# Packed high and low parts and full-width side and top matmuls in a convolution block

## The edit

The ring of loaded patches `d` goes from five slots to three. The high and low parts of a channel are written into buffers of their own, `y_high` (three slots) and `y_low` (two), without the patch rows that only the border matmuls use, and with the even columns of patches ahead of the odd ones (the host orders the patches so). Before, the low part was written over `d`. Each large matmul then reads 256 words in one run, where it read 16 runs of 16 words. The side matmul takes weights of 68 columns from a padded buffer that GpSimd fills for two channels at a time (40 before), the top matmul 96 columns (48 before). What a load waits for changes with it.

```diff
-    D_RING, H_RING = 5, 3
+    D_RING, H_RING, L_RING = 3, 3, 2
...
-        y_high = sb("y_high", [128, H_RING, 2, NPATCH], F32R)
+        y_high = sb("y_high", [128, H_RING, 2, OWN], F32R)
+        y_low = sb("y_low", [128, L_RING, 2, OWN], F32R)
...
+        side_pad = sb("side_pad", [128, 2, P8 + 4 * (WIDE - P8)])
...
+        def own_patches(t):
+            return view(d[:, t % D_RING], 0, [[NPATCH, 2], [NR, NM], [1, NT]])
+        def split(y, slot):
+            return y[:, slot].rearrange("p s (m r) -> p s m r", r=NT)
...
             def load(t):
-                wait(sp, prod[1], t - D_RING + 1)
+                wait(sp, low_set, t - D_RING + 1)
+                wait(sp, small_in, t - D_RING + 1)
...
-                parts = (y_high[:, t % H_RING, s], d[:, t % D_RING, s].bitcast(F32R))
+                parts = (y_high[:, t % H_RING, s], y_low[:, t % L_RING, s])
...
-                        pe.matmul(out[:, j * NT:(j + NJ - 1) * NT].rearrange("p (j r) -> p j r", r=NT), mat[mk][:, t // 2 % 2, start:start + 128],
-                                  view(parts[yk], (2 * j + q - 2) * NR, [[2 * NR, NJ - 1], [1, NT]]),
+                        pe.matmul(out[:, j * NT:(j + NJ - 1) * NT], mat[mk][:, t // 2 % 2, start:start + 128],
+                                  parts[yk][:, q % 2 * (NJ - 1) * NT:(q % 2 + 1) * (NJ - 1) * NT],
...
-                pe.matmul(view(out[0:SIDE], 0, [[(NJ - 1) * NT, 2], [1, NT]]), m_side[:, 2 * (t % CHUNK) + s],
+                at = (2 * (t % 2) + s) * (WIDE - P8)
+                pe.matmul(view(out[0:WIDE], 0, [[(NJ - 1) * NT, 2], [1, NT]]), side_pad[:, t // 2 % 2, at:at + WIDE],
...
-                return pe.matmul(ps[0:NTOP, TOP[s], at:at + NM], m_top[:, 2 * (t % CHUNK) + s], d_top[:, t % SMALL_RING, s], start=True, stop=True)
+                return pe.matmul(ps[0:2 * NTOP, TOP[s], at:at + NM], m_tops[:, slot:slot + 2], d_top[:, t % SMALL_RING, s], start=True, stop=True)
...
+                pe.wait_ge(small_in, t + 1)
...
-                act.copy(y_high[:, t % H_RING, :, 0:USED], d[:, t % D_RING, :, 0:USED]).then_inc(high_set, 1)
+                act.copy(split(y_high, t % H_RING), own_patches(t)).then_inc(high_set, 1)
...
             def low(t):
                 v.wait_ge(high_set, t + 1)
-                v.wait_ge(small_in, t + 1)
-                own = d[:, t % D_RING, :, 0:USED]
-                v.tensor_tensor(own.bitcast(F32R), own, y_high[:, t % H_RING, :, 0:USED].bitcast(F32), ALU.subtract).then_inc(low_set, 1)
+                wait(v, prod[1], t - L_RING + 1)
+                v.tensor_tensor(split(y_low, t % L_RING), own_patches(t), split(y_high, t % H_RING).bitcast(F32), ALU.subtract).then_inc(low_set, 1)
...
+                if t % 2 == 0:
+                    wait(pool, prod[1], t - 2)
+                    at = 2 * (t % CHUNK)
+                    pool.tensor_copy(view(side_pad[:, t // 2 % 2], P8, [[WIDE - P8, 4], [1, NSIDE]]), m_side[:, at:at + 4]).then_inc(side_set, 1)
...
-                pool.tensor_copy(d_top[64:128, k, :, 0:NM - 1], own[64:128, :, NR - 1:NR * (NM - 1):NR])
+                first = lambda m: NR * m - 1
+                pool.tensor_copy(d_top[64:128, k, :, 0:NM // 2], own[64:128, :, first(NM // 2):first(NM):NR])
+                pool.tensor_copy(d_top[64:128, k, :, NM // 2:NM - 1], own[64:128, :, first(1):first(NM // 2):NR])
```

More of the change, by code:

```diff
@@ L36 @@
 SIDE = P8 + NSIDE
+WIDE = 68
 PIECE = 4
@@ L39 @@
 CHUNK = 96
+COLUMNS = tuple(range(0, NM, 2)) + tuple(range(1, NM, 2))
+OWN = NM * NT
 KEPT = TILES - NT
@@ L380, in stage_conv @@
     MAT = (4 * ROW + LEAD) * P8
-    USED = NPATCH - 1
     with ExitStack() as ctx:
@@ L388, in stage_conv @@
         d = sb("d", [128, D_RING, 2, NPATCH])
-        y_high = sb("y_high", [128, H_RING, 2, NPATCH], F32R)
+        y_high = sb("y_high", [128, H_RING, 2, OWN], F32R)
+        y_low = sb("y_low", [128, L_RING, 2, OWN], F32R)
         d_top = sb("d_top", [128, SMALL_RING, 2, NM])
         m_row = sb("m_row", [128, 2 * CHUNK, NROW])
-        m_side = sb("m_side", [128, 2 * CHUNK, SIDE])
-        m_top = sb("m_top", [128, 2 * CHUNK, NTOP])
+        m_side = sb("m_side", [128, 2 * CHUNK, NSIDE])
+        m_tops = sb("m_top", [128, 2 * CHUNK + 1, NTOP])
+        m_top = m_tops[:, 0:2 * CHUNK]
+        side_pad = sb("side_pad", [128, 2, P8 + 4 * (WIDE - P8)])
         mat = [sb(f"mat{k}", [128, 2, MAT], F32R) for k in ("_high", "_low")]
@@ L408, in stage_conv @@
         side_in, small_in, top_done = sem("side_in"), sem("small_in"), sem("top_done")
+        side_set = sem("side_set")
         prod = [sem("prod_x1"), sem("prod_x2")]
@@ L413, in stage_conv @@
         top_out = sem("top_out")
-        CLEARS = 3
+        CLEARS = 4
         block = ctx.enter_context(nc.Block())
@@ L420, in keep_piece @@
             eng.wait_ge(made_ps, n + 1)
-            for store, first, size, at in ((m_row, 0, NROW, 0), (m_side, NROW, NSIDE, P8), (m_top, NROW + NSIDE, NTOP, 0)):
+            for store, first, size in ((m_row, 0, NROW), (m_side, NROW, NSIDE), (m_top, NROW + NSIDE, NTOP)):
                 if first <= k * PIECE < first + size:
-                    own_at = k * PIECE - first + at
+                    own_at = k * PIECE - first
                     out = store[:, :, own_at:own_at + PIECE]
             copy(out, view(ps[:], n % MAKE_RING * 1024, [[1, 2 * CHUNK], [256, PIECE]])).then_inc(made[n % 2], 1)
+        def own_patches(t):
+            return view(d[:, t % D_RING], 0, [[NPATCH, 2], [NR, NM], [1, NT]])
+        def split(y, slot):
+            return y[:, slot].rearrange("p s (m r) -> p s m r", r=NT)
         def own_rows(p):
@@ L511, in side @@
                 out = ps[:, OUT[s] + t % O_RING, 0:TILES]
-                pe.matmul(view(out[0:SIDE], 0, [[(NJ - 1) * NT, 2], [1, NT]]), m_side[:, 2 * (t % CHUNK) + s],
+                at = (2 * (t % 2) + s) * (WIDE - P8)
+                pe.matmul(view(out[0:WIDE], 0, [[(NJ - 1) * NT, 2], [1, NT]]), side_pad[:, t // 2 % 2, at:at + WIDE],
                           d_side[:, t % SMALL_RING, s], start=False, stop=True, skip_group_check=True).then_inc(prod[s], 1)
             def top(t, s):
-                at = t % TOPS * NM
-                return pe.matmul(ps[0:NTOP, TOP[s], at:at + NM], m_top[:, 2 * (t % CHUNK) + s], d_top[:, t % SMALL_RING, s], start=True, stop=True)
+                at, slot = t % TOPS * NM, 2 * (t % CHUNK) + s
+                return pe.matmul(ps[0:2 * NTOP, TOP[s], at:at + NM], m_tops[:, slot:slot + 2], d_top[:, t % SMALL_RING, s], start=True, stop=True)
             for t in range(HID):
@@ L532, in _ @@
                 tiles(t, 1)
+                pe.wait_ge(side_set, t // 2 + 1)
                 side(t, 0)
@@ L614, in _ @@
                 pool.memset(mat[k][:].bitcast(F32), 0.0).then_inc(clear, 1)
-            pool.memset(m_side[:, :, 0:P8], 0.0).then_inc(clear, 1)
+            pool.memset(side_pad[:], 0.0).then_inc(clear, 1)
+            pool.memset(m_tops[:, 2 * CHUNK], 0.0).then_inc(clear, 1)
+            pool.wait_ge(clear, CLEARS)
             for t in range(HID):
                 if t % CHUNK == 0:
-                    pool.wait_ge(made_ps, (t // CHUNK + 1) * PIECES)
+                    pool.wait_ge(made[0], (t // CHUNK + 1) * PIECES // 2)
+                    pool.wait_ge(made[1], (t // CHUNK + 1) * PIECES // 2)
+                if t % 2 == 0:
+                    wait(pool, prod[1], t - 2)
+                    at = 2 * (t % CHUNK)
+                    pool.tensor_copy(view(side_pad[:, t // 2 % 2], P8, [[WIDE - P8, 4], [1, NSIDE]]), m_side[:, at:at + 4]).then_inc(side_set, 1)
                 pool.wait_ge(d_in[t % D_RING], 32 * (t // D_RING + 1))
@@ L820, in tile_order @@
     tiles = np.concatenate([tiles[:, :OFF, :, :-1], tiles[:, OFF:, :, 1:]], 1).reshape(DIM, -1)
-    right = wide[:, :OFF, 16:].reshape(DIM, OFF, NM, P8).transpose(0, 1, 3, 2).reshape(DIM, -1)
+    right = wide[:, :OFF, 16:].reshape(DIM, OFF, NM, P8).transpose(0, 1, 3, 2)[..., COLUMNS].reshape(DIM, -1)
     corner = np.concatenate([img[:, :, W - 5:], img[:, :, :OFF]], 2)
@@ L834, in image_order @@
     top = out[:, 128 * KEPT:].reshape(DIM, 2, OFF, P8, NM)
-    rows = top[:, 0].transpose(0, 1, 3, 2).reshape(DIM, OFF, W)
+    rows = top[:, 0][..., np.argsort(COLUMNS)].transpose(0, 1, 3, 2).reshape(DIM, OFF, W)
     rows = np.concatenate([rows[:, :, :W - P8], top[:, 1, :, :, NM - 1]], 2)
@@ L847, in core_arrays @@
         filt = filt[..., -np.arange(P8) % P8, :]
-    patches = img[:, :NR * P8].reshape(DIM, NR, P8, NM, P8).transpose(3, 1, 2, 4, 0)
+    patches = img[:, :NR * P8].reshape(DIM, NR, P8, NM, P8).transpose(3, 1, 2, 4, 0)[list(COLUMNS)]
     dw = w_dw.reshape(2, HID, 9).transpose(0, 2, 1)
```

## The computation

```python
# x: (4, 96, 256, 256) f32; w_in: 96 -> 384, w_out: 192 -> 96
x0 = group_norm(x)
y  = einsum('oc,bchw->bohw', w_in, x0)
y  = irfft2(rfft2(8x8 patches of y) * fft_filt)
x1, x2 = split(dwconv3x3(y, w_dw))
g  = gelu(relu(dwconv3x3(x1, w_dw3))) * relu(dwconv5x5(x2, w_dw5))
return x + einsum('oc,bchw->bohw', w_out, g)
```

## The kernel as it stood

| what | value |
|---|---|
| time, median of 3 | 1241.24 us (1238.69 to 1250.82) |
| the profiled execution's own time | 1242.3 us |
| its span, slowest core | 1240.8 us (cores 1225.8 to 1240.8) |
| busy, share of the span: PE, DVE, ACT, POOL | 88%, 53%, 47%, 18% |
| from 800 to 900 us (inside the channel loop): PE, DVE, ACT, POOL busy | 100.00, 66.39, 53.06, 32.97 us |
| the same stretch: granted clock, DMA share, GB/s | 1.00, 0.90, 228 |

### One profiled run, no edit

One profiled execution on the slowest core, in us unless ns is written; L12 is line 12 of the kernel. 1 busy time (PEld: TensorE's weight loads), 2 busy tenths in 40 slices (PEclk: granted clock), 3 DMA queues, 4 the chain that ended last, 5 costly groups with the idle time before them and its releaser, 6 DMA issues. The chain is left out here.

```text
span 1240.8 us, 24970 instructions; the slowest of 8 cores (1225.8 to 1240.8 us)
## 1 busy us (share of the span) xinstructions
PE 1093.4 (88%) x7744; PEld 952.6 (77%) x7744; DVE 655.4 (53%) x826; ACT 577.1 (47%) x778; POOL 225.3 (18%) x805
## 2 busy tenths in 40 slices
PE   4765899994998999999997998999999999578787
PEld 4765899994898999999996997999999998122222
DVE  3566677761236666666664335666666665122222
ACT  3543666662224555555554233555555554334333
POOL 1110000001003333333332003333333332000000
PEclk9887899997899999999999898999999999789888
DMA  9992699999556989899888554899888995999997
GB/s 226 271 275 77 213 339 339 341 345 266 146 167 153 228 229 228 228 229 226 230 228 209 165 167 114 226 232 228 227 230 218 236 231 150 239 306 312 309 308 238
DMA packets 130193, 289.37 MB, mean 233 GB/s; under 512 B 26709, under 2 KB 51882, under 8 KB 130048
## 3 DMA queue, kind: packets, MB, share of 16 engines
q1 hardware_dynamic: 122896, 262.79, 77.1%
q0 software_dynamic: 3360, 11.80, 3.7%
q10 hardware_dynamic: 3808, 13.17, 2.9%
HBM read 194.70 MB, written 93.00 MB: 232 GB/s over the span
## 5 line engine op out<-in xcount | busy, mean ns | idle before, releaser
L505 PE MATMUL psC<-y_high,mat_high 128*128 128x256 f32 x1152 | 365.8, 318 | 7.5 <-DVE mat_low L588 7.5
L505 PE MATMUL psC<-y_high,mat_low 128*128 128x256 f32 x1152 | 345.2, 300 | 0.0
L505 PE MATMUL psC<-d,mat_high 128*128 128x256 f32 x1152 | 344.8, 299 | 0.0
L584 DVE TENSOR_TENSOR d<-d,y_high 128x1086 fp32r<-128x1086 f32 x192 | 247.9, 1291 | 138.3 <-POOL d_top L630 128.7
L505 PEld LDWEIGHTS psC<-y_high,mat_high 128*128 128x128 f32 x1152 | 222.1, 193 | 15.8 <-issue 8.0
L505 PEld LDWEIGHTS psC<-d,mat_high 128*128 128x128 f32 x1152 | 223.4, 194 | 0.0
L505 PEld LDWEIGHTS psC<-y_high,mat_low 128*128 128x128 f32 x1152 | 222.8, 193 | 0.0
L545 ACT CAST y_high<-d 128x1086 fp32r<-128x1086 f32 x192 | 209.4, 1091 | 11.9 <-DMA d<-y_d 11.1
L557 ACT ACTIVATE shared<-psC 128x272 f32<-128x272 f32 x192 | 76.5, 398 | 269.1 <-PE psC L512 269.1
L688 PE MATMUL psD<-g,w_out 96*96 96x512 f32 x268 | 137.6, 667 | 46.4 <-ACT g L669 40.1
L493 PE MATMUL psC<-feat,shared 112*128 112x192 f32 x768 | 135.7, 341 | 33.8 <-DMA shared<-in_basis 33.7
(11 more groups left out here) (86 smaller groups left out, 1163.5 us busy)
## 6 DMA issues: line engine op xcount, KB each, us to landing
d<-y_d SPq DMA_DIRECT2D x384, 271.8 KB, 4.6
y_d<-y SPq DMA_DIRECT2D x64, 544.0 KB, 5.5
g<-g_d SPq DMA_DIRECT2D x33, 768.0 KB, 20.1
shared<-in_basis SPq DMA_DIRECT2D x96, 224.0 KB, 2.9
g_d<-shared SPq DMA_DIRECT2D x192, 104.0 KB
y_d<-y SPq DMA_DIRECT2D x64, 272.0 KB, 5.0
xp<-in_x_patches SPq DMA_DIRECT2D x17, 768.0 KB, 12.2
xr<-in_x_tiles SPq DMA_DIRECT2D x33, 384.0 KB, 16.8
```

The lines of the kernel that those rows point to most:

```text
L505: pe.matmul(out[:, j * NT:(j + NJ - 1) * NT].rearrange("p (j r) -> p j r", r=NT), mat[mk][:, t // 2 % 2, start:start + 128], view(parts[yk ...
L584: v.tensor_tensor(own.bitcast(F32R), own, y_high[:, t % H_RING, :, 0:USED].bitcast(F32), ALU.subtract).then_inc(low_set, 1)
```

## On the chip

Change in run time: +23.9%.

The changed kernel takes 1537.88 us (1536.12 to 1539.52) against 1239.97 us, 298 us slower. Some executions of a kernel run in a slower state, and the ratio, 1.2388 with a 95% interval of 1.2352 to 1.2423, is of fast runs alone.

The account below looks back on a forecast made before the run. The circle from load to store, closing within two channels, was to bound the channel loop: 4.48 us a channel against 3.06, 1.42 more, over some 190 channels 270 us. Forecast 1505 us, range 1400 to 1580.

Parts of the forecast that it names:

- The chain: Channel loop: load(u) stands behind store(u-4), gate(u-4) and low(u-2), so a load and what follows must fit two channels, not four.
- The sum: Even channels' loop: load issue, landing, high and low parts, matrices, gate, two store issues, together 8.96 us, 4.48 a channel.
- the load: Start of the even-channel loop: 0.51 us for the second issue of the pair, then 4.2 us for landing.
- The issue: Second issue of the pair of loads in the even-channel loop, put at 0.51 us.
- The 4.2: Landing of a load in us, estimated between the least, 3.9, and the median, 4.7.
- loads that are more thinly spread: Channel loop: fewer loads in flight, so landing was put below the median of 4.7 us, at 4.2.
- The time: Channel loop: 1.42 us more a channel against 3.06, over some 190 channels 270 us; whole kernel 1505 us.
- That TensorE would stand idle: Channel loop: what the tensor engine saves by cheaper matrix products only becomes idle time; no size given.
- The strongest other way: Channel loop stays hidden, DMA engines bound a channel at 2.75 us, 59 us saved, near 1182 us; faster given 0.09.

## Review

### Why the prediction was right

The main cause of the 298 us is the distance at which loads are issued. The load of a channel u is issued by SyncE after the store of channel u-4, the store waits for the gate of that channel, and VectorE runs this gate after the low part of channel u-2. So a load, its landing, the high part, the low part, the matrices, the gate and the stores follow each other in a circle that must close within two channels; before the change it had four. The number that shows it alone: the kernel before, with its five slots and none of the packing, took 1552.63 us when its loads were issued two channels ahead instead of four. The changed kernel, with its loads three ahead in the same three slots, took 1264.8 us, and with loads three ahead and stores one turn later, which makes four channels, 1208.28 us. A step of 4.76, 3.18 and 3.01 us a channel for two, three and four channels of distance, each from 540 to 640 us: the first two are one chain of 9.5 us, shared by two and by three (over the whole loop 4.70, 3.26 and 2.94, so 9.4 and 9.8 us); at four another limit has taken over. SyncE's own waits agree: in that stretch its queue waited 49.3 us for the gate in the changed kernel, 30.8 us with loads three ahead, and not at all with four channels of distance, where it waited 18.8 us for the low part that frees a slot; 2.0 us before the change.

- The chain: the prediction named it link by link from the program's order, and it held. The link that is easiest to miss, that the gate stands behind a later channel's low part on VectorE, was tested alone: with the gate put first the kernel took 1448.11 us, 90 us less than the changed kernel.
- The sum: 8.96 us for two channels were forecast; 9.52 were measured from 540 to 640 us and 9.40 over the whole loop. From the high part to the issue of the next load 4.25 us were forecast and 4.27 passed in the turn from 799.08 to 808.62 us, in part by luck: the two store issues took 0.67 us, not 0.95, and 0.28 us of gaps between the links, which the sum leaves out, made up for it. The term that was mis-sized is the load: 0.51 for the second issue and 4.2 for landing were forecast, 4.71 us, and 5.27 us passed in that turn from the first issue to the high part of the loaded channel. The issue was right: the second transfer of the pair was issued 0.49 us after the first. It landed 4.65 us after that, and the high part began 0.13 us later. The 4.2 was taken from one median over both transfers of a pair. But the high part waits for the second, and that one lands later: from 540 to 640 us 4.4 us after its issue, the first 3.8 (medians; both together 4.3). Before the change, at a DMA share of 0.90 instead of 0.61, it was 5.3 and 4.4: loads that are more thinly spread did land sooner, as the prediction assumed.
- The time: 1.42 us more a channel over 190 channels gave 270 us, and 1505 us was forecast, 6 us under 1241 + 270 without a reason given. Over the two chunks, 190 steps, the loop took 893.5 us against 580.4, 1.65 us more a channel and 313 us in all. Some 17 us came back where the matrices are made, ahead of the first chunk and between the two (10 us in the median of the eight cores), a term that the prediction put at nothing; that part of the closeness is luck. Why the making is shorter was not followed further.
- That TensorE would stand idle: true. Its first large matmuls waited 237.8 us in all for the low part of the matrices, 7.5 us before.
- The strongest other way, a time near 1182 us bounded by the DMA engines, did not happen, but it was no fancy: with the circle taken off the path the same packed matmuls took 1208.28 us, 0.9717 (0.9614 to 0.9820) of the kernel before, at a DMA share of 0.90 to 0.95. What bounds that kernel was not split: its queue also waits for free slots.

That the number of slots or the new copies make the loss was refuted: three slots are enough for 1208.28 us, and five slots were not enough for the kernel before with loads two ahead.

On the store that holds up the load: in the turn from 799.08 us the load's issue follows the store's by 0.15 us and the store's the gate by 0.07 us, and SyncE's queue waited 49.3 of 100 us for the gate. The Trainium skill, DMA: Bandwidth & Descriptors, section Anatomy of one DMA — SWDGE (gpsimd) path, says that a wait for a semaphore takes place on the sequencer that issues and not in the DMA engines; the trace agrees. The same section of the Trainium skill gives a fixed cost of some 2.0 us and a rate of 436 GB/s for one DMA issued from GpSimd, which for a pair of 271.8 KB (of 1024 bytes) moved as one would be an estimate of 2.0 + 556.6/436 = 3.3 us. Here, with loads issued from SyncE, a single transfer took 3.6 us at least and 4.3 in the median, the pair 4.6 at least and 4.9 in the median from its first issue to its last landing, and the measured numbers are the ones to plan with.

### What to carry to other kernels

How far ahead a load is issued is not the number of slots, but the number of turns between it and the newest result that anything ahead of it in its queue waits for. When a ring is made shorter, write the circle load, landing, each engine's work in program order, store, load with the durations of the trace, and divide it by that number of turns; if it exceeds the step of the loop, it is the new step. Moving the issue by one turn can cost nothing in memory: here it was worth 273 us in the same three slots. A landing time for that sum is taken from the transfer that the next engine waits for, not from a median over all.

### What the runs showed of the hardware

One run of 256 words streamed faster through TensorE here than 16 runs of 16. In the timeline of before the large matmuls start 0.13 to 0.14 us apart; the first fence below is that of before, the second of after.

```profile
603.26 0.30 PE L505 MATMUL psC<-y_high,mat_high 128*128 128x256 f32 x1
...
603.40 0.30 PE L505 MATMUL psC<-y_high,mat_low 128*128 128x256 f32 x1
...
603.53 0.30 PE L505 MATMUL psC<-d,mat_high 128*128 128x256 f32 x1
...
603.76 0.34 PE L512 MATMUL psC<-shared,m_side 128*40 128x32 f32 x4
...
603.93 0.34 PE L517 MATMUL psC<-d_top,m_top 128*48 128x32 f32 x4
...
604.21 0.40 PE L505 MATMUL psC<-y_high,mat_high 128*128 128x256 f32 x1
```

```profile
804.40 0.28 PE L520 MATMUL psC<-y_high,mat_high 128*128 128x256 f32 x1
...
804.52 0.28 PE L520 MATMUL psC<-y_high,mat_low 128*128 128x256 f32 x1
...
804.64 0.28 PE L520 MATMUL psC<-y_low,mat_high 128*128 128x256 f32 x1
...
804.76 0.38 PE L528 MATMUL psC<-shared,side_pad 128*68 128x32 f32 x4
...
804.97 0.50 PE L533 MATMUL psC<-d_top,m_top 128*96 128x32 f32 x4
...
805.31 0.37 PE L520 MATMUL psC<-y_high,mat_high 128*128 128x256 f32 x1
```

After, the step is 0.12 us. Over whole traces the median step of the large matmuls is 0.134 us before and 0.120 after. How busy the DMA engines are does not make the difference: with 16 runs it is 0.135 in the kernel before with loads two ahead (DMA share 0.59), with one run 0.119 in the changed kernel with loads three ahead and stores one turn later (up to 0.95). Widening the side and top weights, from 40 to 68 and from 48 to 96 columns, brought nothing that is seen here: from the start of the last large matmul to that of the next channel's first it is 0.68 us before and 0.67 us after.

TensorE's granted clock went down where it had to wait. Between 540 and 640 us it was 0.86 in the changed kernel and in the kernel before with loads two ahead (73 and 75 of 100 us busy), 0.90 with the gate first (77 us busy), and 0.98 with loads three ahead (92 us, and 95 with the stores one turn later as well); 1.00 in the kernel before (100 us). Below 1.00, part of the stretch is at the lower of its two levels, 1.2 GHz. Two stretches of the kernel after show either level (length, busy time and count of PE, PEld, DVE, ACT, POOL, then clock, DMA share, GB/s):

```profile
785.80:787.30 1.50, 1.50 (x9) 1.50 (x8) 0.57 (x2) 0.00 (x0) 0.36 (x1) 0.50 0.83 206
798.00:800.00 2.00, 2.00 (x21) 2.00 (x19) 0.00 (x0) 0.92 (x1) 0.70 (x3) 1.00 0.88 233
```

In the first, large matmuls start 0.21 to 0.22 us apart (785.89, 786.11 and 786.32), in the second 0.12 us. At the lower level the 16 runs cost nothing more: in the kernel before with its loads two ahead the large matmuls, too, start 0.21 us apart from 530.2 to 533.2 us, at a granted clock of 0.50.
